# Static gathers and scatters for the base experts of a mixture-of-experts stage

**Trace summary.** One profiled execution on the slowest core, in us unless ns is written; L12 is line 12 of the kernel. 1 busy time (PEld: TensorE's weight loads), 2 busy tenths in 40 slices (PEclk: granted clock), 3 DMA queues, 4 the chain that ended last, 5 costly groups with the idle time before them and its releaser, 6 DMA issues.

```text
span 585.8 us, 7846 instructions
## 1 busy us (share of the span) xinstructions
PE 412.0 (70%) x1812; PEld 305.8 (52%) x1812; DVE 368.1 (63%) x763; ACT 270.3 (46%) x431; POOL 225.6 (39%) x326
## 2 busy tenths in 40 slices
PE   0388996998888887620799776887965778776700
PEld 0263455777766775420576554665744556555500
DVE  0388434799999987657589666565856666465500
ACT  0442032554444443312588565664844566565500
POOL 3100122655555545411453333554434524446230
PEclk9998999799999999755799989787988898798965
DMA  6940005555221111000489976689787677695437
GB/s 164 335 178 21 0 8 166 185 169 189 79 73 56 40 54 39 38 28 14 147 285 327 327 234 206 182 235 291 230 252 236 188 244 228 174 269 157 52 41 224
DMA packets 44074, 93.20 MB, mean 159 GB/s; under 512 B 4703, under 2 KB 5407, under 8 KB 43716
## 3 DMA queue, kind: packets, MB, share of 16 engines
q1 hardware_dynamic: 38084, 81.63, 42.0%
q0 software_dynamic: 5952, 11.15, 10.2%
HBM read 81.94 MB, written 16.08 MB: 167 GB/s over the span
## 4 chain that ended last, share of the span: by engine, by line
DMA 32%; issue 21%; DVE 15%; PE 11%; POOL 10%; POOLq 6%; ACT 2%; SPq 1%; DVEq 1%; ACTq 0%
DMA sums<-x,row_idx 13%; DMA sums<-xt,row_idx 13%; PE bank L1378 5%; DMA xt<-in_x_dram 5%; POOLq L567 4%; POOL small L549 2%; PE bank L1270 2%; POOL sums L560 2%; POOL row_idx L543 1%; DVE wsel L940 1%; DVE mask L930 1%; DVE ranked L915 1%; DVE attn_n L886 1%; DVE hc L858 1%; POOL rs_a L510 1%
## 5 line engine op out<-in xcount | busy, mean ns | idle before, releaser
L549 POOL DMA_INDIRECT small<-token_rows,row_idx x29 | 38.1, 1313 | 46.9 <-issue 34.3
L560 POOL DMA_INDIRECT sums<-xt,row_idx x19 | 33.0, 1735 | 56.9 <-issue 44.7
L739 ACT CAST xT<-bank 128x512 fp32r<-128x512 f32 x37 | 21.8, 590 | 68.2 <-PE bank L1398 67.8
L1398 PE MATMUL bank<-ident,small 128*128 128x128 f32 x116 | 21.3, 314 | 45.0 <-DMA small<-token_rows,row_idx 44.9
L1193 DVE TENSOR_TENSOR xT_lo<-bank,xT 128x512 fp32r<-128x512 f32 x37 | 25.4, 686 | 43.0 <-ACT xT L739 43.0
L1198 DVE TENSOR_TENSOR xnT_lo<-bank,xnT 128x256 fp32r<-128x256 f32 x37 | 15.7, 425 | 55.5 <-ACT xnT L745 55.0
L560 POOL DMA_INDIRECT sums<-x,row_idx x18 | 29.3, 1626 | 50.8 <-issue 42.7
L1183 DVE TENSOR_TENSOR w_lo<-ring,w_hi 128x1024 fp32r<-128x1024 f32 x38 | 46.3, 1220 | 0.0
L1188 DVE TENSOR_TENSOR w_lo<-ring,w_hi 128x1024 fp32r<-128x1024 f32 x37 | 45.0, 1216 | 0.3 <-issue 0.3
L1183 DVE TENSOR_TENSOR m_lo<-ring,m_hi 128x1024 fp32r<-128x1024 f32 x36 | 43.9, 1219 | 0.0
L1398 PEld LDWEIGHTS bank<-ident,small 128*128 128x128 f32 x116 | 15.1, 157 | 53.6 <-DMA small<-token_rows,row_idx 46.8
(11 more groups left out here) (214 smaller groups left out, 1095.1 us busy)
## 6 DMA issues: line engine op xcount, KB each, us to landing
ring<-in_L_ffn_w_gate_up_dram SPq DMA_DIRECT2D x37, 1024.0 KB
ring<-in_L_ffn_w_down_dram SPq DMA_DIRECT2D x37, 512.0 KB, 8.3
sums<-h SPq DMA_DIRECT2D x12, 256.0 KB, 2.1
token_rows<-xf SPq DMA_DIRECT2D x11, 272.0 KB, 2.0
out_dram<-sums SPq DMA_DIRECT2D x1, 2944.0 KB, 11.2
xt<-in_x_dram SPq DMA_DIRECT2D x6, 460.0 KB
ring<-in_L_tok_W_dram SPq DMA_DIRECT2D x1, 2048.0 KB, 20.1
ring<-in_L_attn_W_out_dram SPq DMA_DIRECT2D x1, 2048.0 KB, 21.7
```

What stands on the lines that cost most here:

```text
L549: pool.indirect_dma_start(xe[r][0:n, :], None, xf_d, bass.IndirectOffsetOnAxis(ap=row_idx[r][0:n, :], axis=0), bounds_check=T - 1, oob_is_ ...
L560: pool.indirect_dma_start(acc_d, bass.IndirectOffsetOnAxis(ap=row_idx[b_.slot(RING)][0:n, :], axis=0), y[b_.slot(YRING)][0:n, :], None, bo ...
L1398: last = pe.transpose(p_xeT[u][:, k * P:(k + 1) * P], xe[r][:, k * P:(k + 1) * P], ident[:, :])
```

**Starting point.**

| | before |
| --- | --- |
| time, median of 3 | 576.98 us |
| span of the profiled execution | 585.8 us |
| TensorE matmul busy | 412.0 us (70%) |
| VectorE busy | 368.1 us (63%) |
| ScalarE busy | 270.3 us (46%) |
| Pool busy | 225.6 us (39%) |
| chain of waits: DMA / issue / DVE / PE / POOL | 32% / 21% / 15% / 11% / 10% |
| software DMA queue (gathers and scatters) | 5952 packets, 11.15 MB |
| hardware DMA queue | 38084 packets, 81.63 MB |

**Computes.**

```
scores = softmax(xf @ w_cls.T)                 # 64 scores: 32 experts with weights, 32 without
topk   = top_k(scores + bias, 8)
w      = scores[topk] / sum * 1.5
# each of the 32 experts takes at most CAP = 256 of the tokens that chose it
gu     = buf @ w_gate_up                       # (tokens, 512) x (512, 512) per expert
y      = (silu(g) * u) @ w_down                # (tokens, 256) x (256, 512) per expert
out    = h + sum over chosen experts of w * y * (1 + weight of the experts without weights)
```

**Patch.** On Pool, the 32 base blocks are written out instead of looped. Their gathers and scatters read the index column of the slot table directly, at an address known when the program is built; the copy to the index ring, the wait on it and the wait of the gather on an earlier scatter remain only for overflow blocks. The flag is no longer loaded for a base block: gathers and scatters both name all 128 rows. Gathers run six blocks ahead instead of four.

```diff
-            def gather(b_, column):
+            def gather(b_, rows_of):
                 r = b_.slot(RING)
-                wait(pool, scattered, (b_.n - RING + 1) * 16)
-                pool.tensor_copy(row_idx[r], slot_row[:, bass.ds(column, 1)]).then_inc(idx_ready, 1)
-                pool.wait_ge(idx_ready, b_.n + 1)
                 wait(pool, y_ready, b_.n - RING + 1)
                 stand(pool)
...
-            def scatter(b_):
+                pool.indirect_dma_start(xe[r][:, :], None, xf_d, bass.IndirectOffsetOnAxis(ap=rows_of, axis=0),
+                                        bounds_check=T - 1, oob_is_err=False).then_inc(gathered[r], 16)
+
+            def add_rows(b_, rows_of, n):
                 pool.wait_ge(y_ready, b_.n + 1)
                 wait(pool, scattered, b_.n * 16)
                 stand(pool)
...
+                pool.indirect_dma_start(acc_d, bass.IndirectOffsetOnAxis(ap=rows_of[0:n, :], axis=0),
+                                        y[b_.slot(YRING)][0:n, :], None, bounds_check=T + P - 1, oob_is_err=True,
+                                        compute_op=ALU.add).then_inc(scattered, 16)
...
-            def sized(e, start):
-                above = pool.value_load(many[0:1, bass.ds(e, 1)], min_val=0, max_val=1)
-                with pool.If(above > 0):
-                    start(P)
-                with pool.If(above < 1):
-                    start(FEW)
+            def slots_of(e):
+                return slot_row[:, e * HALVES:e * HALVES + 1]
+            def scatter_expert(e):
+                add_rows(Step(0, e, RING), slots_of(e), P)
...
-            AHEAD = 4
+            AHEAD = 6
             for e in range(AHEAD):
-                sized(e, gather(Step(0, e, RING), HALVES * e))
+                gather(Step(0, e, RING), slots_of(e))
...
-            expert_steps(pool, expert_step)
+            for e in range(E):
+                if e + AHEAD < E:
+                    gather(Step(0, e + AHEAD, RING), slots_of(e + AHEAD))
+                else:
+                    gather_over(Step(0, e + AHEAD, RING), Step(0, e + AHEAD - E, RING))
+                    stand(pool)
+                if e > 0:
+                    scatter_expert(e - 1)
```

More of the change, by code:

```diff
@@ L587, in gather_over, with add_last @@
                 with pool.If(j.n < count):
[L588 to L593, removed]
-                else:
-                    sized(ahead.n, gather(ahead, ahead.n * HALVES))
-                if not isinstance(e.i, int) or e.off > 0:
-                    sized((e + -1).n, scatter(e + -1))
-            expert_steps(pool, expert_step)
+                    r = b_.slot(RING)
+                    wait(pool, scattered, (b_.n - RING + 1) * 16)
+                    pool.tensor_copy(row_idx[r], slot_row[:, bass.ds(over_expert(pool, j) * HALVES + 1, 1)]).then_inc(idx_ready, 1)
+                    pool.wait_ge(idx_ready, j.n + 1)
+                    gather(b_, row_idx[r])
+            for e in range(E):
+                if e + AHEAD < E:
+                    gather(Step(0, e + AHEAD, RING), slots_of(e + AHEAD))
+                else:
+                    gather_over(Step(0, e + AHEAD, RING), Step(0, e + AHEAD - E, RING))
+                    stand(pool)
+                if e > 0:
+                    scatter_expert(e - 1)
             def over_block(b_, j):
                 gather_over(b_ + AHEAD, j + AHEAD)
-                scatter(b_ + -1)(P)
-            over_steps(pool, over_block, count, finish=lambda b_: scatter(b_)(P))
+                if j.off > 0:
+                    add_rows(b_ + -1, row_idx[(b_ + -1).slot(RING)], P)
+                else:
+                    with pool.If(j.n < 1):
+                        add_rows(Step(0, E - 1, RING), slots_of(E - 1), P)
+                    with pool.If(j.n > 0):
+                        add_rows(b_ + -1, row_idx[RING - 1], P)
+                stand(pool)
+            def add_last(b_):
+                add_rows(b_, row_idx[b_.slot(RING)], P)
+            over_steps(pool, over_block, count, finish=add_last)
             pool.wait_ge(scattered, (count + E) * 16)
```

**After the run.** Change in run time: +3.0%.

The changed kernel takes 591.17 us (589.73 to 591.94) against 578.12 us for the kernel before, measured beside it. The ratio is 1.0295 with a 95% interval of 1.0254 to 1.0336: slower, where 555 us was forecast. The kernel before ran between 568 and 593 us over all comparisons, its slower executions are left out of the ratios, and the traced one, with a span of 585.8 us, was among the slower, so the ratio and not the two medians or the two traces says what a change is worth. That execution lay some 8 us above the median, so the two traces end only 4 us apart where the medians differ by 13.

A forecast was written before the change was run, and what follows sets the result against it. Pool's one-after-another scatters in the expert stage were taken as the bound: a turn falls from 7.83 to 7.14 us (landing 6.84 plus 0.3), 31 turns save 21 us, giving 555 us, range 530 to 582 us.

The forecast's parts named there:

- one turn for all 31 base turns: Expert stage, Pool's chain of scatters: every base turn takes 7.14 us instead of 7.83, counted 31 times.
- the tail behind a landing: Pool, between a landing and the next scatter: loaded count and branches go, leaving an estimated 0.3 us for semaphore and issue.
- the landing: Base scatters, now all of 128 rows: each lands in 6.84 us, the first scatter's time, from the densest stretch.
- The turn of 7.83 us: Base blocks of the kernel before: first scatter at 296.72 us, 32nd at 539.51, so 242.79 / 31 = 7.83 us a block.
- the 21 us that the forecast counted on: Sum over the base blocks of the expert stage: 31 x (7.83 - 7.14) = 21 us off.
- The larger scatters: Base scatters: 128 rows each is the price; 4.85 us on a quiet queue, perhaps as much as 9.79 under the weight stream.
- The look-ahead: Gathers in the expert stage: six ahead instead of four, without an index copy, should end most of TensorE's waits for gathered rows.
- The slower case that the forecast named: Base scatters: 128 rows land in 8.3 us on average, a turn becomes 8.6, time near 600 us; slower by over 1%: 0.17.

**Why the prediction was wrong.**

The forecast was 555 us; the kernel took 591.17 us against 578.12, ratio 1.0295. In what follows a turn is the time from the start of one block's scatter to the start of the next, a landing is the time from the start of a scatter until its rows are in the sums, a base block holds the first 128 places of an expert, and an overflow block the second 128.

**Main cause: a wait that the new look-ahead turned against the scatters.** Before the gather of an overflow block, Pool waits until its slot of the index ring is free, which is counted in landed scatters. With gathers six blocks ahead, that is the scatter which Pool has just started. In five turns near the end of the base blocks Pool therefore stands still until it has landed, and the last six base turns took 59.8 us instead of 39.0 before. Taking this wait away alone brought the time to 570.71 us (ratio 0.9996), putting the scatter ahead of the gather with the wait kept to 569.83 us, and going five blocks ahead to 568.73 us: 20 to 22 us back each time. In the kernel before the same wait stands in every block, and six ahead there took 698.45 us.

**Why a stop of under 3 us costs so much.** The landing that lets Pool go on also lets the other engines go on, and through them the next 1.5 MB of weights. Undisturbed, the next scatter starts 3 us ahead of these weights and lands in about 5 to 8 us. Delayed by the wait, it starts 0.6 us ahead of them and lands in 9.3 to 10.6 us. With the overflow weights cut to a sixteenth, such a scatter landed in 4.8 us and the time fell to 573.61 us; with the overflow gathers cut to 16 rows it still took 9.4 us (587.29 us), so it is the weights. Fills that delay the scatter by 2.5 us, put into 16 turns of the kernel without the wait, cost 79.6 us, twice 16 x 2.5. The kernel before paid for such meetings already: the 11 of its 31 base turns whose scatter starts within 1.5 us of a load of gate and up weights took 9.0 to 11.6 us, the other 20 took 4.6 to 8.6 us. The Trainium skill, DMA: Bandwidth & Descriptors, section Queues, rings and completion order, says that each DMA engine takes turns, packet by packet, between the queues it has work for. By that rule a scatter queued beside a weight load shares its engines with it until one of them is done; the 4.8 us without and 9 to 10 us with the weights agree in direction. No run shows how the 16 engines divided these particular packets.

**Step that failed: one turn for all 31 base turns.** The forecast took a landing of 6.84 us and 0.3 us behind it, 7.14 us, and multiplied it by 31. The change moved the overflow gathers' wait nearer, and the forecast never asked for which scatter they wait at six ahead. The last six turns took 59.8 us where 6 x 7.14 = 42.8 were counted: 17 us.

**Term that was mis-sized: the tail behind a landing.** The forecast left 0.3 us between a landing and the next scatter; it is 0.83 us, against 1.77 and 2.49 us in the two turns with a loaded flag that the forecast read. Over 25 turns that is 25 x 0.53 = 13 us. The trace before showed the size: between its overflow blocks, which load no flag, it is 0.84 us. The two misses account for nearly all of the stretch from the first base scatter to the last: 31 x 7.14 = 221 us were counted, and it took 252 us, against 243 in the trace before.

**Luck: the landing.** Taken over the first 25 turns, the landing came out as forecast: 7.69 us a turn, less 0.83, is 6.86 us. But this mean mixes three turns of 10 to 11.4 us at the start with landings of about 5 to 8 us, and the 6.84 us was read from a scatter of 64 rows, not 128. That shows in the kernel without the wait and with 64 rows where they suffice: Pool's own scatter instruction for the first block takes 1.49 us there, as with 64 rows everywhere, and 1.64 us with 128.

**The baseline.** The turn of 7.83 us came from an execution with a span of 585.8 us, some 8 us above the median, which made the gain look larger. With the wait taken away the trace spans 567.5 us, 18 us less than that one, and yet the time is that of the kernel before (ratio 0.9996). So a good part of the 21 us that the forecast counted on was not there to be gained.

**The larger scatters.** The forecast named them as the price, rightly. On the new code they cost 20 us: with 64 rows where they suffice, the kernel without the wait fell from 570.71 to 550.63 us. On the kernel before, 128 rows throughout gave a ratio of 1.053 (1.0336 to 1.0724), some 30 us. The forecast suspected that 128 rows land in as much as 9.79 us under the weight stream. The weights were the right suspect, for the scatter of 9.79 us had a load 1.4 us behind it. But it was a scatter of 64 rows (Pool's instruction for that block, the 17th, takes 1.44 us in the kernel with 64 rows where they suffice, and 1.59 us with 128). Both sizes land late beside such a load: on the kernel before with six ahead every turn up to block 28 did, 10.9 to 12.2 us with 64 rows and 12.3 to 13.8 us with 128.

**The look-ahead.** That six gathers ahead would end most of TensorE's waits for gathered rows was right, but it had no term in the sum. On the changed kernel with its wait and its 128 rows, four ahead took 593.68 us and five 568.73; on the kernel before, five ahead alone gave a ratio of 0.9865 (0.974 to 0.9989), some 8 us. ScalarE has four y buffers for the rows that the scatters add, so the other engines can run four blocks ahead of the scatters, and a gather that starts four ahead comes too late. What the lateness costs is not only TensorE's wait, which on the kernel before fell from 51.4 to 37.0 us: with four ahead 11 of 31 base scatters start within 1.5 us of a load of gate and up weights, with five ahead 5. On the changed kernel it is 15 with four ahead and 3 with five. That this is how the look-ahead gains is read from the traces and was not tested by itself.

So the measured outcome is gains that the larger scatters cancel, and on top the wait's tail. Five gathers ahead gain some 8 us. The written-out code, with the flag that says 64 or 128 rows read ahead of the waits, gains some 13 us more: 550.63 us with the wait taken away and 64 rows where they suffice, against 563.56 us for the kernel before with five ahead; six gathers instead of five add nothing once the wait is gone (570.71 against 568.73 us). The larger scatters cost 20 us, and the ratio without the wait is 0.9996. The written-out code without the other changes was not run.

**The direction.** The slower case that the forecast named, rows that land in 8.3 us on average, did not come true (6.86 us up to block 25); the kernel became slower by another way.

**What to carry to other kernels.**

When a look-ahead is changed, write down for every wait in its path which event, in how many steps' distance, it now waits for; one step more (five to six) turned a gain of some 8 us into a loss of 120 where the wait stood in every block. In a chain of small dependent transfers beside a bulk stream, count the head start of each link over the next bulk load, since a delay there costs more than its own length. An average turn hides this: sort the turns by that head start before taking a mean. Keep transfers as small as the data allows if a size flag can be read ahead of the waits: static addresses, the flag and the early gathers together took 550.63 us, 4% less than the kernel before (ratio 0.9602, 0.9493 to 0.971).

**What the runs showed of the hardware.**

- An indirect accumulating scatter of 128 rows of 2 KB landed in 4.6 to 4.85 us on a quiet queue, in 4.5 to 8.7 us with a head start of about 3 us over a 1.5 MB load, and in 8.4 to 10.6 us with a head start of 0.45 to 0.65 us, in the changed kernel at a DMA share of only 0.65 over that stretch.
- Pool's own row of such a scatter lasts 1.5 to 2.6 us and does not show the landing, which is seen only where another instruction waits for it. The Trainium skill, Perfetto Trace Analysis, section DMA Instruction — SWDGE (GPSIMD), says that such a row ends with the writing of the descriptors and not with the data; the row of 1.84 us whose data landed 10.1 us after its start agrees.
- From a landing to the next scatter Pool took 0.83 to 0.85 us where no flag is loaded, in the new code and between the overflow blocks of the kernel before, and 1.77 and 2.49 us in two turns with a flag loaded behind the wait.
